# When GpSimd issues the feed-forward weight loads in a post-norm transformer layer

### Which function is being tuned?

```python
x = L0_attn_x                                   # (8, 1024, 256) f32
def attn(x, W_qkv, W_proj):                     # 16 heads of 16, causal
    q, k, v = split(x @ W_qkv.T)
    scores = einsum('bhqd,bhkd->bhqk', q, k) / sqrt(16)
    scores = where(tril, scores, -inf)
    return merge(softmax(scores) @ v) @ W_proj.T
def ffn(x, w_gate, w_up, w_down):               # integer weights (768 x 256), scale 1/127
    h = silu(x @ (w_gate/127).T) * (x @ (w_up/127).T)
    return h @ (w_down/127).T
x = layernorm(x + attn(x, W_qkv, W_proj))
x = layernorm(x + ffn(x, w_gate, w_up, w_down))
```

### What does the change do?

The position at which the step `ff` is sorted into the common order goes from 0.78 to 3.3 rounds. Nothing else differs: the same three loads are issued by the same engine, between other steps of GpSimd.

```diff
 LOAD_FIRST = [-0.836, -6.107]
 QK_SECOND = [(-4.754, -2.579), (-1.611, -1.498)]
 V_SECOND = [-0.785, -0.198, 0.51, 3.63]
-LOAD_FFN = [0.78]
+LOAD_FFN = [3.3]
 LOAD_SECOND = [1.477, 0.271, 3.902, 0.772]
```

### Where does the old version spend its time?

The page is one execution under the profiler, slowest core; times in us unless marked ns, Lnnn a source line. Parts: engine busy times, 40 slices in busy tenths (PEclk is TensorE's granted clock), DMA queues, the critical chain, the costliest instruction groups (busy, mean ns, idle before and its releaser), DMA issues.

```text
span 204.5 us, 3675 instructions; the slowest of 8 cores (198.6 to 204.5 us)
## 1 busy us (share of the span) xinstructions
PE 175.9 (86%) x1391; PEld 74.3 (36%) x1391; DVE 143.7 (70%) x228; ACT 105.7 (52%) x216; POOL 72.8 (36%) x106
## 2 busy tenths in 40 slices
PE   7996999879719888999789999999999998869970
PEld 2341374444402323244223442333323324644650
DVE  3657472899937999999999969888553034875663
ACT  2025222473801928484657977598679684026600
POOL 7500333333421233211671147406573132214631
PEclk9998899999985999999999999999999999999998
DMA  6831395365980000300000000000000000001102
GB/s 167 221 125 25 129 325 185 111 175 163 231 134 4 2 3 0 104 3 0 0 6 0 0 3 0 2 5 0 0 5 0 0 0 3 0 0 53 38 16 103
DMA packets 8241, 11.96 MB, mean 59 GB/s; under 512 B 800, under 2 KB 5664, under 8 KB 8096
## 3 DMA queue, kind: packets, MB, share of 16 engines
q1 hardware_dynamic: 7792, 10.55, 16.7%
q0 software_dynamic: 432, 1.18, 3.7%
HBM read 8.65 MB, written 4.19 MB: 63 GB/s over the span
## 4 chain that ended last, share of the span: by engine, by line
PE 53%; DVE 22%; DMA 8%; issue 7%; ACT 4%; SPq 2%; POOL 1%; POOLq 0%; DVEq 0%
DVE row_max L894 12%; PE ps L1212 11%; PE ps L1258 11%; PE ps L1061 7%; PE ps L1141 6%; PE ps L1190 6%; DMA stack<-qk_rows 5%; DMA x_t<-in_x_t 3%; PE ps L1271 3%; ACT probs L751 3%; PE ps L1226 2%; PE ps L1106 2%; DVE stats L950 2%; PE ps L1147 2%; PE ps L1113 2%
## 5 line engine op out<-in xcount | busy, mean ns | idle before, releaser
L894 DVE TENSOR_REDUCE row_max<-ps 128x2 f32<-128x1024 f32 (+1 forms) x64 | 71.6, 1153 | 19.2 <-PE ps L1147 12.3
L751 ACT ACTIVATE probs<-ps 128x512 f32<-128x512 f32 (+1 forms) x128 | 64.1, 575 | 23.2 <-PE ps L1190 22.5
L1212 PE MATMUL ps<-probs,v_ones 128*32 128x512 f32 (+3 forms) x384 | 42.3, 515 | 0.4 <-DVE o_turned L927 0.2
L1141 PE MATMUL ps<-stack 64*128 64x512 f16 (+3 forms) x192 | 33.4, 338 | 10.0 <-DMA stack<-qk_rows 4.9
L619 POOL TENSOR_SCALAR_AFFINE_SELECT probs<-probs 128x512 f32<-128x512 f32 x32 | 20.4, 638 | 39.2 <-ACT probs L751 19.7
L1190 PE MATMUL ps<-stack 64*128 64x512 f16 (+1 forms) x128 | 31.1, 373 | 2.8 <-ACT probs L751 2.0
L747 ACT ACTIVATE probs<-ps 128x512 f32<-128x512 f32 (+1 forms) x32 | 14.0, 488 | 19.4 <-PE ps L1183 19.1
L1141 PEld LDWEIGHTS ps<-stack 64*128 64x128 f16 x192 | 9.8, 94 | 37.7 <-DVE row_max L894 19.1
L1190 PEld LDWEIGHTS ps<-stack 64*128 64x128 f16 x128 | 8.6, 94 | 24.1 <-ACT probs L751 19.3
L1147 PE MATMUL ps<-above_parts,ident_parts 64*128 64x128 bf16 x256 | 17.1, 216 | 0.0
L1061 PE MATMUL ps<-x_t,wqkv 128*128 128x512 f32 x32 | 16.6, 654 | 0.2 <-DMA x_t<-in_x_t 0.2
(11 more groups left out here) (108 smaller groups left out, 214.8 us busy)
## 6 DMA issues: line engine op xcount, KB each, us to landing
stack<-qk_rows SPq DMA_DIRECT2D x12, 256.0 KB, 3.6
qk_rows<-parts SPq DMA_DIRECT2D x9, 256.0 KB
x_rows<-in_x_rows SPq DMA_DIRECT2D x1, 1024.0 KB, 8.5
out_x<-x_t SPq DMA_DIRECT2D x4, 256.0 KB, 2.5
qk_rows<-spare_rows SPq DMA_DIRECT2D x3, 256.0 KB
wqkv<-in_w_qkv SPq DMA_DIRECT2D x1, 512.0 KB, 4.2
x_t<-in_x_t SPq DMA_DIRECT2D x1, 512.0 KB, 5.9
x_t<-in_x_t SPq DMA_DIRECT2D x2, 256.0 KB, 7.1
```

The source lines that it names most:

```text
L751: act.activation(tile[:, j, 0:w], ps[:, 4 + use % BANKS, 0:w], ACT.Exp, scale=scale_of_exp).then_inc(exp_done, 1)
L894: dve.tensor_reduce(maxima[:, half, :, p, qt % TILES], banks[:, :, 0:w], AX.X, ALU.max).then_inc(free_of(step), 2)
L1141: last_of_bank.append(pe.matmul(ps[:, pair_bank(step, i), c0:c0 + w], stack[g][rows, c, Q, p, tile_cols(qt % TILES)], stack[g][rows, half, ...
L1212: last = pe.matmul(ps[32 * j:32 * j + 32, O_BANK, c0:c0 + w * P], v_ones[:, kt, g * HG + j, :], probs[slot_count[n, s] % RING][:, j, 0:w * ...
```

### How fast was the old version?

| | |
|---|---|
| time, median of 3 runs | 207.81 us (206.26 to 209.04) |
| profiled execution | 206.21 us, span of its slowest core (core 2) 204.5 us |
| spans of cores 0 to 7 | 203.3, 198.6, 204.5, 203.7, 204.2, 201.2, 201.8, 204.0 us |
| granted TensorE clock of cores 0 to 7 | 0.978, 0.992, 0.971, 0.979, 0.978, 0.985, 0.982, 0.974 |
| busy share on core 2 | PE 86%, DVE 70%, ACT 52%, POOL 36% |
| weight loads on core 2 | issued at 50.32, 51.12 and 51.65 us; landed after 6.6, 8.8 and 11.1 us |
| `stack<-qk_rows`, 12 loads on core 2 | 3.6 us from issue to landing (median), 10.0 us (longest) |

### What happened to the run time?

Run time went up by 0.97%.

The kernel became slower: 209.88 us against 207.99 us, medians of 20 runs each, ratio 1.0097 with a 95% interval of 1.0068 to 1.0126. A few executions fall into a slower state of the chip (one of the 20 after the change took 227.7 us), and the ratios here leave them out, so that they can differ slightly from the quotient of the medians. The profiled execution took 210.22 us; its slowest core is now core 5 with a span of 208.5 us (cores 0 to 7: 208.0, 204.4, 203.1, 206.4, 206.2, 208.5, 202.0, 206.7). The step `ff` is executed by GpSimd alone and no other position changed, so the order of the work is the same on TensorE, VectorE, ScalarE and SyncE; on GpSimd only the three load issues moved.

A forecast was written before the change was run, and what follows sets the result against it. It took a transfer to bound the kernel where the change acts, with VectorE the limit afterwards. Core 4 or one like it would end at about 201.2, 3.3 us below 204.5; plus 1.7 us gives 202.9 us, range 200.2 to 205.9.

The forecast's parts named there:

- the old pause: TensorE's stall for the query/key block near 60 us mostly goes, winning 5.1 us on core 2, 3.35 on core 4.
- the new collision: Fifth-round row maxima, issued at 80.49 and needed at 85.60, meet the weights' flow; expected cost up to 1 us.
- the strongest way to end slower: Weights hold row maxima until about 90; TensorE pauses 4.4 us at 85.6, clock falls, second query/key block late; about 210 us.
- The clock: TensorE's granted clock, 0.71 and 0.81 in 61 to 70 us, should stay near full; nothing added, VectorE being the limit.
- GpSimd's slack: On GpSimd, the 2 us of issuing the weight loads at their new place was said to have slack.

### Why was the prediction wrong?

**Main cause.** The weights, issued 0.2 to 1.5 us ahead of the row maxima of the fifth round, held up that small transfer until about the time when they themselves had landed: 9.24 us on the slowest core, core 5. TensorE stood still for 4.67 us and then ran at a lower granted clock, which cost about 3 us more. With the same loads issued 4.7 us behind the row maxima, TensorE did not wait for the row maxima, the clock stayed full from 80 to 100 us, and the kernel took 202.43 us, a ratio of 0.978 to the kernel before, where the change gave 1.0097.

**That the old pause would go, and what it was worth: right.** The forecast was that TensorE's wait for the query/key block near 60 us would vanish, worth 5.1 us on core 2 and 3.35 us on core 4, read from VectorE's idle time. From the issue of the block loads to the first gate product, core 2 needed 116.91 - 48.55 = 68.4 us before and 111.37 - 48.40 = 63.0 us with the loads issued behind the row maxima, where there is neither collision; core 4 needed 116.65 - 50.22 = 66.4 us before, and core 5, which there issued its block loads as late as core 4 did before, 113.15 - 50.19 = 63.0 us. That is 5.4 and 3.5 us. The forecast of 202.9 us was close to the time without any collision, 202.43 us. (The spans that it names, 199.7 and 201.2 us, are about 0.3 us above what its terms give, 204.5 - 5.1 = 199.4 and 204.2 - 3.35 = 200.85; it says nothing of that difference.)

**The price of the new collision: the step that failed.** The forecast allowed "up to 1 us" for the row maxima meeting the weights. On core 5, the slowest, it measured 4.67 us of wait and 3.0 us of slower work (34.3 against 31.3 us from the end of the wait to the first gate product), 7.7 us together; the span of core 5 was 208.5 us after the change and 200.9 us with the loads issued behind the row maxima, a difference of 7.6 us. So 3.5 to 5.4 us were won, and 7.7 us lost on the core that sets the end. Over the eight cores the wait was 1.9 to 5.1 us and the slower work 1.1 to 3.25 us.

**Why the term was too small.** The forecast took over a duration from issue to landing that such a transfer had before the change, 5.85 us (which was core 0's; core 4's was 6.12 us). But there the row maxima were issued late in the weights' flow. The chain of core 4 before, and its last weight load:

```profile
58.85 6.12 DMA stack<-max_rows
```

```profile
L613 POOL DMA_DIRECT2D wdown<-in_w_down x1: 548/548/548, 53.3 to 53.3; - x1
...
DMA to landing us min/median/max: 11.5/11.5/11.5
```

The row maxima landed at 64.97 and the last weights at 64.8; on cores 0 and 3 before, the row maxima landed 0.5 and 0.8 us ahead of the last weights. What carried over was not the 6 us but the landing at about the time of the weights. After the change the four cores with the longest waits (0, 3, 5 and 7) show it again: row maxima at 86.14, 85.96, 86.48 and 84.96 us, last weights at 86.4, 85.8, 86.9 and 85.4 us. Counted that way, from rows that were there to be read, the loads issued at 79 to 80.5 would have landed about 91 (an estimate), against a need at 85.6: a pause of about 5 us. The forecast named this as the strongest way to end slower, at about 210 us (measured 209.88). Its wait of 4.4 us and the fall of the clock came true; the second block load that it also made late there held up nothing. But its range ended at 205.9 us, and it gave an end over 2% slower 4 in 100, while 210 us itself lies within 2%: so this outcome had no chance of its own, and the small price of the collision was not weighed against it.

The Trainium skill, "DMA: Bandwidth & Descriptors", section "Queues, rings and completion order", says that the semaphore update that ends a transfer lands on each DMA engine only after all earlier writes of that engine, those of its other queues included. The landings above, within 0.5 us of each other on cores 0, 3, 5 and 7, agree with it. On the other four, where TensorE waited 1.9 to 2.7 us, the row maxima landed from 0.2 us behind to 1.1 us ahead of the last weights (on core 2 at 81.76 against 82.65 us), so they were not held to the very end of the loads everywhere. Whether it is this rule or plain sharing of the engines that held the row maxima is not separated by any run here. Part of the 9.24 us passed in SyncE's issuing itself: the second of its two issuing instructions took 1.4 to 1.5 us on cores 0, 3, 5 and 7 and 0.6 us on the others, for a reason that is not shown.

**The clock.** The forecast added nothing for the granted clock, as VectorE was taken for the limit. That held for the old pause, within 0.3 us. Behind the new one it did not. The pause and what follows it on core 5 (stretch, length, then busy time of PE, PEld, DVE, ACT and POOL, granted clock, DMA share, GB/s):

```profile
82.30:86.50 4.20, 0.00 (x0) 0.00 (x0) 1.15 (x2) 0.00 (x0) 0.00 (x0) 0.87 0.98 214
86.50:90.00 3.50, 3.47 (x18) 0.86 (x19) 1.23 (x1) 2.07 (x4) 0.00 (x0) 0.50 0.11 38
90.00:93.00 3.00, 3.00 (x15) 1.34 (x13) 2.20 (x3) 2.07 (x4) 0.00 (x0) 0.50 0.02 5
93.00:96.00 3.00, 3.00 (x11) 1.29 (x9) 1.47 (x2) 1.09 (x2) 0.62 (x1) 0.56 0.00 0
96.00:100.00 4.00, 4.00 (x34) 1.83 (x33) 3.30 (x9) 1.51 (x3) 0.00 (x0) 1.00 0.00 0
```

TensorE did nothing from 82.3 to 86.5 us. Then it was busy practically without a gap at a granted clock of 0.50, which is the lower of its two levels, 1.2 of 2.4 GHz, and from 96 us at 1.00. From 90 to 100 us it was busy 10.00 us while VectorE was busy 6.96, so TensorE had become the limit. When the pause was filled with products of zeros, the cores with at most 0.5 us of it left, seven of eight, kept the full clock and took 31.3 us, where core 5 had taken 34.3 us, from the end of the wait to the first gate product. The Trainium skill, "TensorE: Matmul & The Clock Gate", section "What's actually happening", puts the clock at 1.2 GHz for an idle engine and 2.4 GHz for a busy one; the first three score products took 1.03 us after the pause and 0.59 us where there was none, which agrees, as do the granted clocks above.

**GpSimd's slack: right.** Its issuing of the loads delayed no engine in this stretch: the list of waits of core 5 from 70 to 100 us names no wait of TensorE, VectorE or ScalarE for GpSimd.

### What carries over to other kernels?

When a bulk load is moved away from one latency-critical transfer, look at which small transfer is issued next to its new place, and count that transfer's landing from the landing of the bulk load, not from durations that it had elsewhere. Let the small transfer go first: here issuing the same three loads 4.7 us behind it, or one of them ahead and two behind, turned a loss of 1% into a gain of 2%. A wait on TensorE can have a second price in the granted clock, here 3 us behind a wait of 4.67 us; it shows where TensorE and not VectorE is the limit behind the wait.

### What did the runs show of the hardware?

A transfer of two times 4 KB, issued by SyncE, took 9.24 us on the slowest core behind three loads of 384 KB each that GpSimd had issued on another queue, and landed 0.4 us ahead of the last of them; the separate queue gave it hardly a way past. A pause of TensorE of 4.67 us was followed by a granted clock of 0.50 from 86.5 to 93 us, although TensorE was busy all that time, and cost about 3 us on top of itself. With products of zeros in the pause, seven of eight cores kept the clock at 1.00 from 80 to 100 us.
